# Attention scores of four graph items in four column groups, and another order of VectorE's work

**Profile.** One profiled execution on the slowest core, in us unless ns is written; L12 is line 12 of the kernel. 1 busy time (PEld: TensorE's weight loads), 2 busy tenths in 40 slices (PEclk: granted clock), 3 DMA queues, 4 the chain that ended last, 5 costly groups with the idle time before them and its releaser, 6 DMA issues. The chain is left out here.

```text
span 5293.1 us, 117762 instructions
## 1 busy us (share of the span) xinstructions
PE 4179.3 (79%) x31817; PEld 3402.8 (64%) x31818; DVE 3215.2 (61%) x8121; ACT 1220.5 (23%) x4200; POOL 2695.8 (51%) x2941
## 2 busy tenths in 40 slices
PE   6598989989899887898899889977566666666666
PEld 5477777777777666777777777765344444444444
DVE  6466666666566753666666666675566666666666
ACT  3222222222222452222222222223000000000002
POOL 4455555555555124555555555533555555555550
PEclk8799999999999898999999999989777777777778
DMA  3333333333333123333333333325333333333333
GB/s 91 96 95 99 96 100 95 100 98 97 99 97 95 46 81 85 96 100 94 99 95 98 96 100 99 97 82 176 93 105 103 105 104 104 105 105 102 105 101 102
DMA packets 333897, 521.04 MB, mean 98 GB/s; under 512 B 152887, under 2 KB 219617, under 8 KB 333809
## 3 DMA queue, kind: packets, MB, share of 16 engines
q0 software_dynamic: 120320, 338.39, 23.8%
q1 hardware_dynamic: 213489, 181.58, 12.4%
HBM read 484.14 MB, written 35.46 MB: 98 GB/s over the span
## 5 line engine op out<-in xcount | busy, mean ns | idle before, releaser
L665 POOL DMA_INDIRECT gathered<-table,idx x2496 | 2502.3, 1003 | 2052.0 <-POOLq L354 1368.7
L1086 PE MATMUL pS<-gathered,Dm 128*128 128x264 f32 x4992 | 1768.7, 440 | 315.0 <-DVE gathered L1501 198.9
L1480 DVE TENSOR_TENSOR acc_mem<-acc_mem,pS 128x264 f32 x2496 | 1056.4, 423 | 531.8 <-PE pS L1086 176.0
L1040 PE MATMUL pL<-reluT,attpad 128*128 128x128 f32 x6656 | 1061.1, 282 | 282.0 <-ACT reluT L823 160.0
L1040 PEld LDWEIGHTS pL<-reluT,attpad 128*128 128x128 f32 x6656 | 888.5, 194 | 345.7 <-ACT reluT L823 182.9
L1086 PEld LDWEIGHTS pS<-gathered,Dm 128*128 128x128 f32 x4992 | 837.9, 210 | 392.6 <-DVE gathered L1501 234.5
L823 ACT ACTIVATE reluT<-pZ 128x256 f32<-128x256 f32 x1664 | 620.8, 382 | 1990.6 <-PE pZ L1035 1548.1
L1029 PE MATMUL pZ<-DT,x 128*128 128x128 bf16 x9984 | 1037.8, 220 | 8.8 <-DVE DT L1443 8.8
L1029 PEld LDWEIGHTS pZ<-DT,x 128*128 x9984 | 856.0, 99 | 291.8 <-issue 17.8
L1035 PE MATMUL pZ<-ident,gathered 128*128 128x128 f32 x3328 | 934.5, 281 | 10.6 <-DMA gathered<-table,idx 7.9
L1501 DVE TENSOR_TENSOR gathered<-gathered 128x512 f32<-128x512 f32 x1248 | 855.4, 686 | 0.0
(11 more groups left out here) (224 smaller groups left out, 3359.7 us busy)
## 6 DMA issues: line engine op xcount, KB each, us to landing
DT<-rel_dram SPq DMA_DIRECT2D x156, 512.0 KB
gathered<-table,idx POOLq DMA_INDIRECT x2496
flags<-flag_dram SPq DMA_DIRECT2D x832, 32.0 KB
span_row<-flag_dram SPq DMA_DIRECT2D x1664, 0.1 KB
table<-xls SPq DMA_DIRECT2D x147, 132.0 KB
gathered<-table SPq DMA_DIRECT2D x98, 132.0 KB, 2.1
gathered<-in_x SPq DMA_DIRECT2D x98, 128.0 KB, 2.2
hx_dram<-gathered SPq DMA_DIRECT2D x49, 128.0 KB, 1.7
```

The lines of the kernel that those rows point to most:

```text
L665: nc.gpsimd.indirect_dma_start(out=G[:, b, i, :], out_offset=None, in_=tab[l], in_offset=bass.IndirectOffsetOnAxis(ap=idx[:, b, i:i + 1], ...
L1040: nc.tensor.matmul(pL[:, 0:P], attpad[:, q, GI - 1 - i:9 * GI - 1 - i], reluT[:, i % 4, q * P:(q + 1) * P], start=(i == 0 and q == 0), sto ...
L1086: nc.tensor.matmul(pS[:, i % 4, 0:ROW], Dm[:, i % 8, :], G[:, at[0], at[1], :], start=True, stop=True).then_inc(seg_done, 1)
L1480: link(v.tensor_tensor(acc_at(n), acc_at(n), pS[:, n % 4, 0:ROW], ALU.add))
```

**Starting point.**

| | before |
|---|---|
| median of 3 runs | 5287.44 us (5284.88 to 5299.27) |
| the profiled execution: time, span | 5294.93 us, 5293.1 us |
| TensorE busy | 4179.3 us, 79% |
| VectorE busy | 3215.2 us, 61% |
| GpSimd busy | 2695.8 us, 51% |
| ScalarE busy | 1220.5 us, 23% |
| mean granted TensorE clock | 0.909 of full speed |

**Computes.**

```python
xl = (x @ Wl).reshape(n, H, C)
xr = (x @ Wr).reshape(n, H, C)
e = leaky_relu(xl[src] + xr[dst], 0.2)
logits = einsum('ehc,hc->eh', e, att)
m = segment_max(logits, dst)
ex = exp(logits - m[dst])
denom = segment_sum(ex, dst)
out = segment_sum(xl[src] * (ex / denom[dst])[:, :, None], dst) + b
```

**Modification.** In layers 0 and 1 the scores of four items are taken together. The padded attention weights are 32 columns wide in place of 128, and item 4k+a writes its scores to PSUM partitions 32a to 32a+31; so the rows of the logits are ordered by item within four, head, and k, and the flags, copies and products that follow use that order. A fifth slot is added to the Relu's buffer. In all layers VectorE weights the pair of items of the next step in place of this one, makes one-hots for two items at a time in place of four, and puts them between the two sums of a step. A new semaphore, `added`, tells TensorE that the first sum and the one-hots are there.

```diff
@@ -17,6 +17,9 @@
 
 P = 128
 GI = 16
+Q = 4
+K4 = GI // Q
+ATT0 = K4 - 1
 D = 256
 ROW = D + 8
 WIN = 9 * GI - 1
...
@@ -104,7 +107,7 @@
         Dm = sb("Dm", [P, 8, P])
         src_items = Dm[:].rearrange("p n e -> p (n e)")[:, 0:ITEMS].bitcast(I32)
         s_all = Dm[:].rearrange("p n e -> p (n e)")[:, 0:8 * TILES].rearrange("p (t h) -> p t h", h=8)
-        reluT = sb("reluT", [P, 4, D])
+        reluT = sb("reluT", [P, 5, D])
         flags = sb("flags", [P, 2, 4, P])
         F1 = sb("F1", [P, P])
         B1 = sb("B1", [P, P])
...
@@ -125,7 +128,7 @@
         selfs = sb("selfs", [P, TILES, 4])
 
 
-        attpad = sb("attpad", [P, 2, WIN])
+        attpad = sb("attpad", [P, 2, P // Q + ATT0])
 
         g_at = [0]
 
...
@@ -394,13 +398,29 @@
 
             return ap[:, 0:GI * H].rearrange("p (h i) -> p i h", h=H)
 
+        def by_turn(ap, H):
+
+            return ap.rearrange("p (a h k) -> p a h k", a=Q, h=8)[:, :, 0:H, :]
+
+        def heads_first(row):
+
+            return row.rearrange("o (a h k) -> o h k a", a=Q, h=8)[:, 0:4]
+
+        def in_turns(ap):
+
+            return ap.rearrange("o h (k a) -> o h k a", a=Q)
+
+        def relu_slot(i):
+
+            return reluT[:, 4 if i % (2 * Q) == Q else i % Q, :]
+
         def part(t, n):
 
             return x3[:, bass.ds(t, 1), n, :].rearrange("p o c -> p (o c)")
 
         def att_column(q):
 
-            return attpad[:, q, GI - 1:GI - 1 + 4 * GI].rearrange("p (h i) -> p h i", i=GI)[:, :, 0]
+            return attpad[:, q, ATT0:ATT0 + 4 * K4].rearrange("p (h k) -> p h k", k=K4)[:, :, 0]
 
         def turned_block(k):
 
...
@@ -512,9 +532,16 @@
                     if not (static(G1) and G1 < 2):
                         sp.wait_ge(flags_free, 1)
                         take(sp, (flags_free, 1))
-                    for h in range(H):
-                        sp.dma_start(flags[h * GI:(h + 1) * GI, b].rearrange("p f e -> p (f e)"),
-                                     flag_dram[bass.ds(k0, GI), :]).then_inc(flags_in[b], 16)
+                    if l == 2:
+                        for h in range(H):
+                            sp.dma_start(flags[h * GI:(h + 1) * GI, b].rearrange("p f e -> p (f e)"),
+                                         flag_dram[bass.ds(k0, GI), :]).then_inc(flags_in[b], 16)
+                    else:
+                        of_group = flag_dram[bass.ds(k0, GI), :].rearrange("(k a) f -> a k f", a=Q)
+                        for a in range(Q):
+                            for h in range(H):
+                                at_h = a * (P // Q) + h * K4
+                                sp.dma_start(flags[at_h:at_h + K4, b].rearrange("p f e -> p (f e)"), of_group[a]).then_inc(flags_in[b], 16)
                     with nc.allow_non_contiguous_dma(reason="one flag of each chunk, for each head"):
                         for r, (f, e) in enumerate(((2, P - 1), (3, 0))):
                             of = flag_dram[bass.ds(k0, GI), f * P + e:f * P + e + 1].rearrange("k o -> o k")
...
@@ -801,7 +828,10 @@
 
                 def linear(r):
 
-                    nc.scalar.activation(per_h(lin, 8), G[:, r, :, D:ROW], ACT.Copy).then_inc(lin_ready, 1)
+                    if l == 2:
+                        nc.scalar.activation(per_h(lin, 8), G[:, r, :, D:ROW], ACT.Copy).then_inc(lin_ready, 1)
+                    else:
+                        nc.scalar.activation(by_turn(lin[:], 8), G[:, r, :, D:ROW].rearrange("p (k a) h -> p a h k", a=Q), ACT.Copy).then_inc(lin_ready, 1)
 
                 up, settle, state = tally()
 
...
@@ -820,18 +850,25 @@
                             nc.scalar.activation(first_row[:, 0:1], DT[:, c, 0:1], ACT.Copy).then_inc(logits_copied, 1)
                         if first and l < 2:
                             act.wait_ge(zt_done, up(zt_done))
-                            nc.scalar.activation(reluT[:, i % 4, :], z_slot(i), ACT.Relu).then_inc(relu_done, 1)
+                            nc.scalar.activation(relu_slot(i), z_slot(i), ACT.Relu).then_inc(relu_done, 1)
                         if second and i == 2:
                             act.wait_ge(ends_turned, up(ends_turned))
                             for r in range(2):
-                                ends = pM[0:1, r * P:r * P + GI * H].rearrange("o (h k) -> o h k", h=H)
-                                to = end_row[0:1, r, 0:H * (GI + 1)].rearrange("o (h k) -> o h k", h=H)
-                                ins = nc.scalar.activation(to[:, :, 1 - r:GI + 1 - r], ends, ACT.Copy)
+                                ends = pM[0:1, r * P:(r + 1) * P]
+                                to = end_row[0:1, r, 0:H * (GI + 1)].rearrange("o (h k) -> o h k", h=H)[:, :, 1 - r:GI + 1 - r]
+                                if l == 2:
+                                    ins = nc.scalar.activation(to, ends.rearrange("o (h k) -> o h k", h=H), ACT.Copy)
+                                else:
+                                    ins = nc.scalar.activation(in_turns(to), heads_first(ends), ACT.Copy)
                             ins.then_inc(rows_ready, 1)
                             nc.scalar.activation(first_row[:, 1:2], DT[:, c, 0:1], ACT.Copy, scale=-1.0, bias=1.0).then_inc(dt_free, 1)
                         if second and i == 6:
                             act.wait_ge(dif_turned, up(dif_turned))
-                            nc.scalar.activation(G[:, c, :, D:D + H], per_h(pM[:, P:2 * P], H), ACT.Exp).then_inc(ex_ready, 1)
+                            if l == 2:
+                                nc.scalar.activation(G[:, c, :, D:ROW], per_h(pM[:, P:2 * P], H), ACT.Exp).then_inc(ex_ready, 1)
+                            else:
+                                nc.scalar.activation(G[:, c, :, D:D + H].rearrange("p (k a) h -> p a h k", a=Q), by_turn(pM[:, P:2 * P], H),
+                                                     ACT.Exp).then_inc(ex_ready, 1)
                             nc.scalar.activation(me[:], pM[:, 0:P], ACT.Copy).then_inc(m_ready, 1)
                         if second and i == 7:
                             act.wait_ge(drop_ready, up(drop_ready))
...
@@ -1015,6 +1052,8 @@
 
                         if i == 0:
                             pe.wait_ge(dt_ready, up(dt_ready))
+                        if l < 2 and i % Q != 1 and (second or i >= 2):
+                            pe.wait_ge(relu_done, up(relu_done))
                         moving = DT[:, b, i * P:(i + 1) * P]
                         if l == 2:
                             for s in range(3):
...
@@ -1035,10 +1074,13 @@
                             mm = nc.tensor.matmul(z_slot(i)[:, half], G[:, b, i, half], ident[:], is_transpose=True, start=False, stop=True)
                         mm.then_inc(zt_done, 1)
 
-                    def score(i):
+                    def scores(k, more):
+
+                        pe.wait_ge(relu_done, up(relu_done, more))
                         for q in range(2):
-                            nc.tensor.matmul(pL[:, 0:P], attpad[:, q, GI - 1 - i:9 * GI - 1 - i],
-                                             reluT[:, i % 4, q * P:(q + 1) * P], start=(i == 0 and q == 0), stop=False)
+                            for a in range(Q):
+                                nc.tensor.matmul(pL[a * (P // Q):(a + 1) * (P // Q), 0:P], attpad[:, q, ATT0 - k:ATT0 - k + P // Q],
+                                                 relu_slot(Q * k + a)[:, q * P:(q + 1) * P], start=(k == 0 and q == 0), stop=False)
 
                     for i in range(GI):
                         freed = (l < 2 or i % 4 == 0) and (late if i <= GI // 2 else second)
...
@@ -1081,7 +1121,12 @@
                                 nc.tensor.matmul(pM[:, 264:264 + H], ones_row[:], fr[:, 2, 0:H], start=True, stop=True).then_inc(fx_spread, 1)
                         at = weighed(i, b, second, late)
                         if at:
-                            if i % 2 == 0:
+                            opening, closing = not late and i < GI // 2 + 4, not second and i >= GI // 2 - 2
+                            if i == GI // 2 and not late:
+                                pe.wait_ge(wg_done, up(wg_done))
+                            if i % 2 == 0 and not opening:
+                                pe.wait_ge(added, up(added))
+                            if i % 2 and not closing:
                                 pe.wait_ge(wg_done, up(wg_done))
                             nc.tensor.matmul(pS[:, i % 4, 0:ROW], Dm[:, i % 8, :], G[:, at[0], at[1], :], start=True, stop=True).then_inc(seg_done, 1)
                         if first and i % 4 == 3 and i + 1 < GI:
...
@@ -1425,8 +1470,8 @@
 
             def edge_dve(l):
                 H = heads(l)
-                HG = H * GI
                 RW = H * (GI + 1)
+                HG = P
 
                 def by_head(row):
                     return row[0:1, 0:RW].rearrange("o (h k) -> o h k", h=H)
...
@@ -1482,19 +1527,27 @@
                     if late:
```

(59 more changed lines are left out.)

**Effect.** Run time went up by 0.7%.

The changed kernel takes 5326.57 us (median of 10 runs, 5310.17 to 5339.45) beside 5286.91 us before (10 runs, 5276.03 to 5300.85): a ratio of 1.007, with a 95% interval of 1.0054 to 1.0086. It is slower by 0.7%, where about 6% less was forecast.

A forecast was written before the change was run, and what follows sets the result against it. TensorE was taken to set the pace in the first two layers. From 5287 us, 320 us for scores and 20 us for the third layer were subtracted, giving about 4950 us, range 4760 to 5240.

The forecast's parts named there:

- The price of the new scores: Scores in layers 0 and 1: only neighbours overlap, nine passes for sixteen, saving 0.19 us an item, 320 us.
- nearly all on the path: TensorE's scores, 0.45 us an item, about 750 us over 1664 items, nearly all counted as setting the kernel's time.
- TensorE sets the pace: Layers 0 and 1: TensorE is the limit, busy 1173 of 1300 us, 1.81 us an item.
- The clock: TensorE's clock falls as it idles; part of the way to 5320 us, with no size of its own.
- VectorE's order: VectorE's reordering hides waits of 43.2 and 20.7 us, adds some 90 us of one-hot starts; third layer gains 20 to 40.
- The strongest rival of the prediction: Narrow matmuls run serially at 0.11 us, TensorE's clock falls, extra starts and flag loads: 5320 us; chance of slower 0.10.

**Why the prediction was wrong.**

**The main cause.** A faster TensorE bought nothing in layers 0 and 1, because near the start of each gather from GpSimd TensorE's results reach the waiting engines late, and TensorE can be at most two items ahead of the Relu that waits for them. In layer 0 of the changed kernel 268 of 726 starts of an idle ScalarE or VectorE that waited for TensorE came late (over 0.3 us after the usual 0.04 us, or 0.15 us for additions), by 2.13 us in the median. The numbers that show it: with the gathers replaced by bare signals the kernel before took 4434 us and the changed one 3927 us, 507 us less, 400 of them in the two layers whose scores changed; with them the changed one was 40 us slower, at 5327 and 5287 us. With GpSimd kept busy for about the same time but starting no DMA the changed kernel took 3998 us; with gathers of one thirty-third of the bytes it took 5329 us. Without gathers, with or without that arithmetic, no start in layer 0 came late; with the short rows 279 of 731 did.

Point by point:

- *The price of the new scores was mis-sized, to the careful side.* The prediction let only neighbouring items overlap and took 0.19 us an item. All four groups overlap: sixteen instructions take 0.57 us, and scores fall from 0.47 to 0.15 us an item, 0.32 us.
- *The step that failed: "nearly all on the path".* TensorE was busy 1173 of 1300 us, and this was read as "TensorE sets the pace". Of the missing 127 us 95 were waits at the scores, 67 of them for the Relu by the profile's own account, and 29 were waits at the sums. ScalarE was busy only 344 us, and yet 190 of its Relus in layer 0 started late, by 1.24 us in the median. The old scores filled a part of the time that these late starts take anyway; this is inferred from what came back when they shrank. With the scores at a third, gaps of 0.3 us and more grew from 0.21 to 0.40 us an item and smaller delays from 0.03 to 0.20 us: 0.36 us given back for 0.32 us saved. TensorE waited 170 us for the Relu in the same 1300 us, 112.0 of them at the scores of four items and 57.5 at the slot for the next sum of rows.
- *The clock.* It was named only as part of the way to the slow side. The granted clock was 1.00 between 300 and 1600 us before, with TensorE busy 1173 us, and 0.94 after, with 1058 us busy; it stood at 1.2 GHz for 11% of the stretch from 300 to 1700 us and at 2.4 GHz for the rest, before for 0.5%. It was 1.00 again where TensorE was busy 795 of 800 us, without gathers. It is a part of the delays above: of the 0.20 us an item of smaller delays, 0.08 us lie in the stretches at 1.2 GHz (before under 0.01). No run held the clock up, so what it would have given back is not known.
- *VectorE's order was judged rightly in kind.* It hides the wait ahead of the products (20.7 to 0.7 us in the stretch of layer 0), and the third layer gained 57 us where 20 to 40 us were said. Put in alone, it made the kernel 1.1% faster (5226 beside 5282 us); the column groups put in alone made it 0.7% slower (5324 us). The loss therefore comes with the column groups: 42 us with VectorE's old order, about 100 us with the new one.
- *The range had its top at 5240 us*, and the measured time lies above it. The strongest rival of the prediction named 5320 us, by narrow matmuls one after another, and came near by luck. The matmuls overlapped and the gain went into waits; only its falling clock was seen.

What stays open. The two parts do not add up: +42 and -56 us alone, +40 us together. In the profiles the third layer keeps its gain, while layers 0 and 1 are 1 and 13 us over before with the column groups alone and 42 and 39 us over with both parts. The executions with the column groups alone spread from 5290 to 5336 us, though, and its profile is of the fastest. No run shows why the parts don't add up. Nor was it tried by itself what the sixteen flag loads a group (four before) cost; the changed kernel without gathers has them too, and was 507 us faster. More room than two sums was not tried, nor were scores of four items put one item later, where two thirds of the waits for the Relu now stand. The number of gathers and of their rows was not varied either. Why TensorE's results come late, inside the chip, no run here can say.

**What to carry to other kernels.**

Before you price less work on the busiest engine, look at how late its consumers start: compare the end of a producer's record with the start of the consumer that waited for it, over several items. Where the consumer was idle in between, as here for 1 to 2 us, shorter work may only lengthen the wait. Where a semaphore update has no record, the start of the consumer still tells. In a kernel that starts a DMA from GpSimd for each small item, count the gathers as a cost to what TensorE hands on. Fewer or larger gathers, or more buffers for TensorE, are what we would try first; no run here has tried them.

A cheap test of such a bound is to leave out the suspected partner in both versions: what the change is worth without it (here 507 us) tells that the change works and where its gain is lost.

**What the runs showed of the hardware that was not expected.**

- Near the start of a GpSimd gather TensorE's results reach engines that have nothing to do with it late. Where TensorE ended 0.2 to 1.3 us after a gather's start, 193 of 528 waiting starts in layer 0 were late before the change, with a gather of 945 ns in the median; without gathers none of 936 was. In the third layer 71 of 221 were late, by 4.4 us in the median. What ScalarE and VectorE signal was late in none of 990 cases. GpSimd arithmetic of about the same length delays nothing (0 of 861). The late share hardly depends on the bytes: 268 of 726 at 1056 bytes a row, 279 of 731 at 32.
- Matmuls of 32-bit floats into four column groups overlap fully, even with the two passes of one group next to each other: the median spacing of the sixteen starts was 0.007 us, beside 0.112 us for the wide ones.
- Where TensorE's sequencer has run ahead, its products with an address from a register start 0.056 us apart. Otherwise, as behind a wait, they can come 0.124 us apart, some 450 times in layer 0 after the change and each time with a register instruction between the two. This is part of the wider spacing in layer 0, which grew from 0.03 to 0.09 us an item even without gathers.
